# The floor of the normed rows' quantisation scale is made on GpSimd from the mean square, and VectorE takes two short steps for the scale

## The diff under test

Write ms for the mean square plus RMS_EPS. Before, GpSimd made ms to the power -0.5, and VectorE made max(rowmax * inverse rms, EPS), its reciprocal, and 127 * reciprocal * inverse rms. Now GpSimd makes EPS * sqrt(ms), in two one-column steps as before, and VectorE makes max(rowmax, EPS * sqrt(ms)) / 127 and its reciprocal, with which hw is quantised. The dequantisation factor gets one more one-column step on GpSimd, the power -0.5 of EPS^2 * ms, and its product has three factors in place of two; the weights' part of it carries EPS in place of 1/127.

```diff
@@ GpSimd
             def dequant_normed(t):
                 if t >= 2:
                     pool.wait_ge(out_set, t - 1)
-                dequant(sH[t % 2], t, (5, 6), 4, maxH, dqH_set)
+                sc = sH[t % 2]
+                pool.wait_ge(ms_set, t + 1)
+                TT(sc[:, 7:8], sc[:, 1:2], neg_half[:], ALU.pow).then_inc(rms_set, 1)
+                if t == 0:
+                    pool.wait_ge(w_made[5], W_DEQUANT)
+                pool.wait_ge(scH, t + 1)
+                pool.wait_ge(rms_set, t + 1)
+                TS(sc[:, 6:7], sc[:, 4:5], sc[:, 7:8], wdq[:, 5:6], ALU.mult, ALU.mult).then_inc(dqH_set, 1)
...
-            def inverse_rms(t):
+            def floor_normed(t):
                 pool.wait_ge(sq_set, t + 1)
                 sc = sH[t % 2]
-                TT(sc[:, 1:2], sc[:, 0:1], rms_eps[:], ALU.add).then_inc(ms_set, 1)
+                TS(sc[:, 1:2], sc[:, 0:1], RMS_EPS, EPS * EPS, ALU.add, ALU.mult).then_inc(ms_set, 1)
                 pool.wait_ge(ms_set, t + 1)
-                TT(sc[:, 2:3], sc[:, 1:2], neg_half[:], ALU.pow).then_inc(rms_set, 1)
+                TT(sc[:, 2:3], sc[:, 1:2], half_one[:], ALU.pow).then_inc(floor_set, 1)
 
             def quantise_normed(t):
-                pool.wait_ge(facH, t + 1)
+                pool.wait_ge(recH, t + 1)
                 if t >= 1:
                     pool.wait_ge(qH_set, t)
-                TS(hw[t % 2], hw[t % 2], sH[t % 2][:, 7:8], MAGIC16, ALU.mult, ALU.add).then_inc(qH_set, 1)
+                TS(hw[t % 2], hw[t % 2], sH[t % 2][:, 5:6], MAGIC16, ALU.mult, ALU.add).then_inc(qH_set, 1)
...
@@ GpSimd's list: inverse_rms(t) becomes floor_normed(t) at each of its eight places
-            inverse_rms(1)
+            floor_normed(1)
             with_x(3)
             dequant_normed(1)
             mix0(3)
...
@@ ScalarE
             def quantise_normed(t):
-                act.wait_ge(facH, t + 1)
+                act.wait_ge(recH, t + 1)
                 if t >= 1:
                     act.wait_ge(qH_set, t)
-                AT(hw[t % 2], hw[t % 2], ACT.Identity, bias=magic16[:], scale=sH[t % 2][:, 7:8]).then_inc(qH_set, 1)
+                AT(hw[t % 2], hw[t % 2], ACT.Identity, bias=magic16[:], scale=sH[t % 2][:, 5:6]).then_inc(qH_set, 1)
...
@@ VectorE
-                norm = (1.0 / 16, 1.0 / 16, 1.0 / 32, 1.0, 1.0, 1.0 / 127)[i]
+                norm = (1.0 / 16, 1.0 / 16, 1.0 / 32, 1.0, 1.0, EPS)[i]
...
             def scale_normed(t):
-                dve.wait_ge(rms_set, t + 1)
+                dve.wait_ge(floor_set, t + 1)
                 dve.wait_ge(maxHW, t + 1)
                 sc = sH[t % 2]
-                TS(sc[:, 4:5], sc[:, 3:4], sc[:, 2:3], EPS, ALU.mult, ALU.max).then_inc(maxH, 1)
-                dve.wait_ge(maxH, t + 1)
+                TS(sc[:, 4:5], sc[:, 3:4], sc[:, 2:3], 1.0 / 127, ALU.max, ALU.mult).then_inc(scH, 1)
+                dve.wait_ge(scH, t + 1)
                 RECIP(sc[:, 5:6], sc[:, 4:5]).then_inc(recH, 1)
-                dve.wait_ge(recH, t + 1)
-                TS(sc[:, 7:8], sc[:, 5:6], sc[:, 2:3], 127.0, ALU.mult, ALU.mult).then_inc(facH, 1)
```

More of the change, by code:

```diff
@@ L125, in adaln_ffn_kernel @@
         ones = sb("ones", [P, P])
-        magic16, neg_bias16, neg_magic, neg_half, rms_eps = (sb(n, [P, 1]) for n in
-            ("magic16", "neg_bias16", "neg_magic", "neg_half", "rms_eps"))
+        magic16, neg_bias16, neg_magic, neg_half, half_one = (sb(n, [P, 1]) for n in
+            ("magic16", "neg_bias16", "neg_magic", "neg_half", "half_one"))
         ident16 = sb("ident16", [P, P], F16)
@@ L210, in adaln_ffn_kernel @@
         g1_ready, u1_ready, silu1_set, h1_set, hw_set = (sems(n) for n in ("g1_ready", "u1_ready", "silu1_set", "h1_set", "hw_set"))
-        sq_set, ms_set, rms_set, maxHW, maxH, recH, facH, dqH_set, qH_set, t4_ready, qHT_set, y1_ready, out_set = (sem(n) for n in
-            ("sq_set", "ms_set", "rms_set", "maxHW", "maxH", "recH", "facH", "dqH_set", "qH_set", "t4_ready", "qHT_set",
+        sq_set, ms_set, floor_set, rms_set, maxHW, scH, recH, dqH_set, qH_set, t4_ready, qHT_set, y1_ready, out_set = (sem(n) for n in
+            ("sq_set", "ms_set", "floor_set", "rms_set", "maxHW", "scH", "recH", "dqH_set", "qH_set", "t4_ready", "qHT_set",
              "y1_ready", "out_set"))
@@ L513, in _ @@
             cut(0, 3, 1)
-            inverse_rms(0)
+            floor_normed(0)
             times_ln(1, 0)
@@ L542, in _ @@
             times_ln(2, 1)
-            inverse_rms(2)
+            floor_normed(2)
             dequant_normed(2)
@@ L548, in _ @@
             times_ln(3, 1)
-            inverse_rms(3)
+            floor_normed(3)
             dequant_normed(3)
@@ L555, in _ @@
             times_ln(4, 1)
-            inverse_rms(4)
+            floor_normed(4)
             times_ln(5, 0)
@@ L561, in _ @@
             times_ln(5, 1)
-            inverse_rms(5)
+            floor_normed(5)
             dequant_in1(6)
@@ L568, in _ @@
             times_ln(7, 0)
-            inverse_rms(6)
+            floor_normed(6)
             dequant_normed(6)
-            inverse_rms(7)
+            floor_normed(7)
             dequant_normed(7)
@@ L1238, in set_constants @@
                 for cell, value in ((magic16, MAGIC16), (neg_bias16, -BIAS16), (neg_magic, -MAGIC), (neg_half, -0.5),
-                                    (rms_eps, RMS_EPS), (ones, 1.0)):
+                                    (half_one, 0.5), (ones, 1.0)):
                     nc.vector.memset(cell[:], value).then_inc(cst_set, 1)
```

## What the kernel has to compute

```python
def activation_quant(x):                                   # EPS = 1e-5
    s = 127 / clip(max(abs(x), axis=-1), EPS)
    return clip(round(x * s), -128, 127) / s

def rms_norm(x, weight):                                   # RMS_EPS = 1e-6
    return weight * (x * rsqrt(mean(x * x, axis=-1) + RMS_EPS))

h = silu(bit_linear(x, w_gate)) * bit_linear(x, w_up)
h = rms_norm(h, ln_weight)
return bit_linear(h, w_down)      # activation_quant(h) times the ternary w_down
```

## Baseline

| | |
|---|---|
| median of 3 runs | 166.11 us (165.83 to 166.15) |
| the profiled execution, its own time | 165.7 us |
| its span in the trace | 163.9 us |
| busy: TensorE, VectorE, ScalarE, GpSimd | 115.2, 146.4, 129.3, 109.7 us |
| chain that ended last | VectorE 44%, TensorE 33%, issue 11%, ScalarE 4%, DMA 4%, GpSimd 1% |

### Profiler output for the unedited kernel

One profiled execution on the slowest core, in us unless ns is written; L12 is line 12 of the kernel. 1 busy time (PEld: TensorE's weight loads), 2 busy tenths in 40 slices (PEclk: granted clock), 3 DMA queues, 4 the chain that ended last, 5 costly groups with the idle time before them and its releaser, 6 DMA issues.

```text
span 163.9 us, 3020 instructions
## 1 busy us (share of the span) xinstructions
PE 115.2 (70%) x850; PEld 89.2 (54%) x860; DVE 146.4 (89%) x306; ACT 129.3 (79%) x193; POOL 109.7 (67%) x138
## 2 busy tenths in 40 slices
PE   0002016508879867999989999899999999778073
PEld 0002015304469763679865799668779968544062
DVE  0299999999999999999999999999999879989942
ACT  3396999999998699988889998598787486849530
POOL 0068472999999999987997997985333319544500
PEclk9999999999999999999999999999999999999759
DMA  2999999500000000000000000000000000010001
GB/s 52 354 416 407 409 406 333 186 0 0 2 0 6 0 0 0 0 6 0 0 0 4 0 2 4 32 0 34 6 0 0 4 32 0 32 38 2 32 0 64
DMA packets 7041, 11.73 MB, mean 72 GB/s; under 512 B 497, under 2 KB 5233, under 8 KB 7025
## 3 DMA queue, kind: packets, MB, share of 16 engines
q1 hardware_dynamic: 6736, 11.40, 18.6%
q10 hardware_dynamic: 288, 0.14, 0.5%
HBM read 10.49 MB, written 1.05 MB: 70 GB/s over the span
## 4 chain that ended last, share of the span: by engine, by line
DVE 44%; PE 33%; issue 11%; ACT 4%; DMA 4%; POOL 1%; DVEq 1%; ACTq 0%
PE bank L940 16%; PE had_pair L945 9%; PE bank L935 9%; DVE nd L1319 7%; DVE nd L1311 7%; DVE dprod L1349 5%; DMA k_pl<-fT_dram 4%; DVE xk_pl L1373 3%; DVE sH L1505 3%; DVE sF L1432 2%; DVE h L1405 2%; DVE h_both L1485 2%; POOL hw_both L431 1%; DVE s L1386 1%; DVE xk_pl L1295 1%
## 5 line engine op out<-in xcount | busy, mean ns | idle before, releaser
L931 PE MATMUL bank<-wsum,ones 128*128 128x1 f32 x12 | 3.3, 348 | 29.1 <-ACT wg L616 12.2
L431 POOL TENSOR_TENSOR hw_both<-h_both,lnw_sb 128x512 f32<-128x512 f32 x12 | 16.1, 1344 | 9.8 <-DVE h_both L1485 9.8
L1319 DVE TENSOR_TENSOR_SCAN nd<-rate_ps,nd 128x256 f32<-128x256 f32 x32 | 20.2, 667 | 0.0
L931 PEld LDWEIGHTS bank<-wsum,ones 128*128 128x128 f32 x12 | 3.0, 312 | 29.9 <-issue 29.9
L945 PE MATMUL had_pair<-const_sb,hC 128*128 128x128 f32 x128 | 17.2, 278 | 0.4 <-ACT qF L677 0.4
L945 PE MATMUL had_pair<-const_sb,hT 128*128 128x128 f32 x128 | 17.1, 276 | 0.0
L945 PEld LDWEIGHTS had_pair<-const_sb,hC 128*128 128x128 f32 x128 | 15.8, 192 | 1.2 <-issue 0.9
L945 PEld LDWEIGHTS had_pair<-const_sb,hT 128*128 128x128 f32 x128 | 15.8, 192 | 0.7 <-issue 0.4
L1349 DVE RECIPROCAL dprod<-dprod 128x256 f32<-128x256 f32 x8 | 13.9, 1738 | 0.0
L1485 DVE SCALAR_TENSOR_TENSOR h_both<-bank,s,sg 128x512 f32<-128x512 f32 x16 | 11.8, 744 | 1.7 <-PE bank L940 1.3
L320 POOL TENSOR_TENSOR own<-xk_pl,k_pl 128x512 f32<-128x512 f32 x7 | 9.6, 1367 | 4.5 <-DVE xk_pl L1295 2.9
(11 more groups left out here) (133 smaller groups left out, 394.8 us busy)
## 6 DMA issues: line engine op xcount, KB each, us to landing
stage<-w0g_dram SPq DMA_DIRECT2D x1, 1024.0 KB, 8.3
stage<-w0u_dram SPq DMA_DIRECT2D x1, 1024.0 KB, 10.3
stage<-w0d_dram SPq DMA_DIRECT2D x1, 1024.0 KB, 14.8
hw_both<-w1g_dram SPq DMA_DIRECT2D x1, 1024.0 KB, 16.7
h_both<-w1u_dram SPq DMA_DIRECT2D x1, 1024.0 KB, 15.4
x_pl<-x_dram SPq DMA_DIRECT2D x1, 1024.0 KB, 12.9
stage<-w1d_dram SPq DMA_DIRECT2D x1, 1024.0 KB, 5.8
out_dram<-x_pl SPq DMA_DIRECT2D x8, 128.0 KB, 1.7
```

The source lines that it names most:

```text
L431: TT(hw[t % 2][:, cols(j)], h1[t % 2][:, cols(j)], lnw_sb[:, cols(j)], ALU.mult).then_inc(hw_set[j], 1)
L1319: nc.vector.tensor_tensor_scan(rows, decay[:, l, kk, b:b + 1].to_broadcast([P, T]), rows, 0.0, ALU.mult, ALU.add).then_inc(back_set[m], 1)
```

## Timing with the edit

Run time stayed within half a per cent, up by 0.34%.

The changed kernel takes 166.57 us (median of 22 runs, 165.64 to 166.98) against 166.02 us before (median of 22 runs, 165.30 to 166.22). The ratio is 1.0034, 95% interval 1.0022 to 1.0046: it is slower by 0.55 us, and the predicted range ended at 166.2 us.

What follows compares the result with a forecast made beforehand. VectorE was taken to bound the kernel almost everywhere around the change (busy 89%). Savings of 0.25 + 0.13 + 0.13 = 0.51 us, another 0.1 us for tiles 0, 1 and 5, nothing counted for GpSimd's power: 165.5 us, range 164.9 to 166.2 us.

Steps and rivals of the forecast that it cites:

- The step that failed: Tiles 0 and 1, GpSimd full: its work runs up to 1.1 us later, the next mixing has about 0.8 us to spare.
- a gap of TensorE: TensorE's idle time behind the first-layer tile that GpSimd's mixing feeds, with about 0.8 us to spare ahead of it.
- a power's 0.56 us a tile: The added second power on GpSimd, priced at 0.56 us for each tile.
- this way to the other side: Two powers at 94 to 100 us not absorbed; late mixing costs 0.9 us against 0.5 us saved: 166.5 us; slower: 0.12.
- the sum: VectorE's removed third step: 0.25 + 0.13 + 0.13 = 0.51 us, another 0.1 us for tiles 0, 1 and 5 together.
- the counted 0.25 us: Last tile, 155.96 to 156.21 us: ScalarE's quantisation waits for VectorE's third step, nothing overlaps, so all 0.25 us goes.
- the 0.26 us counted for tiles 4 and 6: At 137.89 and 154.06 us VectorE has more work queued behind the third step, so only 0.13 us goes each time.
- Tile 4's quantisation: GpSimd's quantisation from 138.41 us, behind the added power: about 0.6 us later, nothing counted, as TensorE and VectorE have other work.
- Tiles 2, 3 and 7: Here the second power, 0.56 us a tile, should fit into GpSimd's wait for VectorE's scale.
- Tile 6: Its second power, 0.56 us, should also fit into GpSimd's wait for VectorE's scale.
- The rival that fell: Posed with the experiments, no chance given: shorter VectorE list gives nothing itself; loss comes from where the tail meets TensorE's clock.

## Afterwards

### Why the prediction was wrong

The forecast was 165.5 us, half a microsecond saved. The kernel took 166.57 us, 0.55 us more than before.

**Main cause, shown.** GpSimd's second power, with the wait of the product behind it, for the first two of the eight tiles, where GpSimd had no idle time to take it in. With that power left out for these two tiles alone the kernel took 165.30 us (0.9956 of the kernel before, the changed kernel is at 1.0034); with it left out for all eight, 164.93 us (0.9946). In the changed kernel's trace GpSimd's mixing of the first layer's last batch starts 2.14 us later than before, at 101.71 in place of 99.57 us. TensorE idles 1.75 us for it and VectorE, behind TensorE, 0.65 us; VectorE also waits 0.82 us for tile 1's floor, which stands behind tile 0's power. With the power left out for the two tiles, both waits of VectorE are gone and TensorE's is 0.35 us. The longer product of three factors stayed in both kernels. With nothing at all added on GpSimd the kernel took 164.55 us (0.9918), so the product may cost up to 0.4 us more; the intervals overlap.

**The step that failed: for the first two tiles GpSimd's work would run up to 1.1 us later, and the mixing's 0.8 us to spare and a gap of TensorE would take that in, so nothing was counted.** Three things in it were wrong. The price was a power's 0.56 us a tile, while GpSimd was in fact held longer by 0.93 us for tile 0 (1.07 against 0.14 us) and by 1.34 us for tile 1 (1.48 against 0.14 us): the power's 0.56 us, about 0.2 us until the product that needs the power could start, the product of three factors at 0.34 us in place of 0.19 us, and for tile 1 another 0.44 us because VectorE's mixing ran at the same time (1.00 us for a power that takes 0.56 us alone). Counted from tile 0's row maximum, the mixing came 2.37 us later, three times what it had to spare. Second, a full engine hands its delay to everything behind it in its list, and only one consumer, the mixing, was looked at: tile 1's floor was late as well, and VectorE waited for it. Third, the gap of TensorE did not take the rest in: VectorE waited for TensorE. With the steps moved to places that looked free, the mixing was less late, but VectorE waited 0.86 us for the denominators of batch 3 instead, and the kernel took 166.08 us.

The prediction did name this way to the other side, with 166.5 us, but gave slower by over 0.2% a chance of only 0.12. That its 166.5 us is so near to 166.57 us is luck: it set 0.9 us of cost against 0.5 us saved, while the removed step by itself saved 1.38 us, and all that was added on GpSimd cost about 1.9 us behind the shorter list (0.9918 to 1.0034). Both terms were about half of what the runs show, and the errors nearly cancel.

**The removed step: the sum lacked its largest term.** With VectorE's third step left out and nothing added, the kernel took 164.55 us against 165.93 us: 1.38 us, where 0.6 us was counted. At the very end the counted 0.25 us was there: from tile 7's row maximum to the quantisation 1.77 us in place of 2.02 us. Of the 0.26 us counted for tiles 4 and 6, 0.07 us was there: from 109 us to tile 7's row maximum 45.29 us in place of 45.36 us. What was missing from the sum is a collision near 99.6 us, which the rows before showed without being read so: VectorE's mixing of the second layer's batch 2 began at 99.56 us, GpSimd's of the first layer's batch 3 at 99.57 us, and VectorE's took 1.82 us. One wait that holds GpSimd's mixing back, with nothing removed, brought VectorE's down to 0.74 us and the kernel to 165.03 us (0.9935). So 1.0 us of the kernel before was this collision. Without the third step VectorE arrives there 0.50 us earlier (two tiles at 0.25 us) and goes first: from tile 0's row maximum to the second layer's last reciprocal near 109 us the trace is 1.35 us shorter, of which 0.50 us are the two steps and 0.87 us the mixing (1.82 to 0.95 us). These stages make 1.67 us up to the last quantisation, 0.3 us more than the medians differ; behind it this trace is 0.71 us longer than the one before, at the lower clock. The 0.25 us a tile is itself a correction. The sum took 0.13 us where other work was queued, the time from the third step's start to the next instruction's; but with the step also goes its wait for the reciprocal. For tile 4 the next instruction began 0.33 us after the reciprocal's start before (137.69 to 138.02 us) and 0.10 us after (137.89 to 137.99 us).

The Trainium skill, page "SBUF — State Buffer", section "SBUF: two separate sides", says that the port pair which VectorE and GpSimd share is "an exclusive lock, not a bandwidth split", taken by whichever starts first when a VectorE instruction has two SBUF inputs. These traces agree: a VectorE instruction of 0.74 us took 1.82 us beside a GpSimd one of 1.27 us, and a GpSimd product of 0.19 us took 0.64 us beside VectorE's. In the four traces in which VectorE's mixing came second (the kernel before, the changed one, the third step left out, the power alone) it ended 0.54 to 0.55 us after the end of the GpSimd instruction ahead of it. So it waited for that end, though 0.2 us of its own 0.74 us must have passed during the wait; no run tells why. In the kernel before VectorE's instruction began 0.01 us ahead of GpSimd's mixing and still came second. A short GpSimd product had begun at 99.43 us and ran to 99.62 us, so that GpSimd may have held the ports already; this was not tested.

**Why the two parts do not add.** The third step alone is worth 0.82% less, the power alone 0.25% more, both together 0.34% more. Either part by itself takes most of the collision away: VectorE's mixing took 0.95 us without the third step, 0.85 us with the power alone, 1.09 us with both, 0.74 us where nothing ran beside it. Once the power is there, the shorter VectorE list gives nothing that the intervals separate from zero (1.0025 against 1.0034), since VectorE only arrives earlier at its waits for GpSimd and TensorE.

**The middle and the end.** Tile 4's quantisation was expected 0.6 us later and free; it began 1.21 us later (138.41 to 139.62 us) behind its power and the product of three factors, and VectorE, which was 0.03 us ahead of the trace before at the end of that tile's scale, was 0.16 us behind it at the rounding that reads this quantisation. Tile 5, whose power the prediction did not place, was quantised 0.69 us later (144.97 to 145.66 us), but TensorE transposed it only 0.12 us later than before (146.96 to 147.08 us). Tiles 2, 3 and 7 did fit into GpSimd's waits. Tile 6 did not: its power took 1.09 us beside a two-input product of VectorE, tile 7's floor came after it, and VectorE waited 0.39 us. All of it is small: from 109 us to the last quantisation the two traces differ by 0.11 us.

**The rival that fell.** That the loss comes from TensorE's clock in the tail. The two profiled runs do differ by 0.71 us behind the last quantisation (5.07 against 5.78 us). But with the power left out for all tiles the same stretch took the same 5.78 us, and the kernel was 1.0 us faster than before. In the eight traces the stretch takes 4.54 to 5.78 us, the shortest and the longest both with the short VectorE list. The medians differ by 0.55 us, which the stages ahead of it make up without it. The clock does spread the times. Of the changed kernel's 22 executions, the ten with a mean granted clock of 0.979 have a median of 166.28 us, the twelve others 166.71 us. The kernel before has 165.70 us (13 executions) and 166.19 us (10) in the same two groups beside the first experiments, 166.01 us (10) and 166.24 us (2) beside the later ones. At like clock the change costs between 0.27 and 0.58 us; these executions are of different series, so that the size is rough, and the sign is not.

### What to carry to other kernels

Before one-column work is moved from one full engine to another, price it there with everything that it brings: the wait between two dependent steps, the slower form of the instruction, and the next two or three consumers of that engine's list. Look for instructions in the stretch that take longer than their siblings of the same shape: here 1.82 us against 0.74 us marked a collision between VectorE and GpSimd that was worth more than the 0.5 us the change was to save, and one added wait made the kernel 1.0 us faster. VectorE's four mixings of this shape took 1.11, 1.80, 1.82 and 0.74 us in the kernel before; the second, at 67.34 us, ran beside a GpSimd product that began at 67.32 us, and no run tried to part those two. Parts of a change that both move such a collision must be measured alone and together.

### What the runs showed of the hardware

A GpSimd step of one column per partition is not free: an add or a product took 0.19 us, a product of three factors 0.34 us, a power 0.55 us (1.00 and 1.09 us beside a VectorE instruction with two inputs in SBUF), and the product that reads a power's result began 0.18 to 0.21 us after the power's end.

In the five kernels whose VectorE list has two steps, VectorE stood idle 0.56 to 0.57 us ahead of the second gated half of tile 6 (near 149 us); in the three kernels with three steps it was 0.20 us. Before, VectorE began 0.10 us after the end of TensorE's product that feeds it (148.57 to 148.67 us), in the changed kernel 0.47 us after it (148.70 to 149.17 us):

```profile
148.67 0.75 DVE L1485 SCALAR_TENSOR_TENSOR h_both<-bank,s,sg 128x512 f32<-128x512 f32 x1 [0.20 <-PE bank L940]
```

```profile
149.17 0.75 DVE L1493 SCALAR_TENSOR_TENSOR h_both<-bank,s,sg 128x512 f32<-128x512 f32 x1 [0.57 <-PE bank L948]
```

The chain of waits in the changed kernel names nothing for it:

```profile
148.75 0.42 issue
```

This takes back 0.36 us of what the shorter list gains between 109 us and the end, of which 0.07 us was left when the third step alone was removed. It goes with the length or the content of VectorE's list; why, no run here tells.
